# Cross-attention, pass 1: one projection product moved from after to before the scores of every fourth cycle

### What does this kernel compute?

```python
q = x @ Wq.T + bq
k = context @ Wk.T + bk
v = context @ Wv.T + bv
...
attn = jnp.einsum('bihd,bjhd->bhij', q, k) * SCALE    # 16 heads of 32, 512 queries, 8192 keys
attn = jax.nn.softmax(attn, axis=-1)
out = jnp.einsum('bhij,bjhd->bihd', attn, v)
```

### What was edited?

The numbers of products behind the scores of each four cycles were 4, 5, 4, 5, by whole-number division of 72 by 16; they become 4, 5, 5, 4. All 72 products keep their order.

```diff
         NPROD = 2 * G * KC * len(PASSES)
+
+        SHARE = (4, 5, 5, 4) * (CYCLES // 4)
+        assert sum(SHARE) == NPROD
         UNIT = KC * len(PASSES)
...
                             scores(c, s, b, 2 * y)
                             scores(c, s, b, 2 * y + 1)
                             if exists(left, 1):
-                                for k in range(y * NPROD // CYCLES, (y + 1) * NPROD // CYCLES):
+                                for k in range(sum(SHARE[:y]), sum(SHARE[:y + 1])):
                                     products(c + 1, 1 - s, k)
```

### What did one profiled run look like?

One profiled execution on the slowest core, in us unless ns is written; L12 is line 12 of the kernel. 1 busy time (PEld: TensorE's weight loads), 2 busy tenths in 40 slices (PEclk: granted clock), 3 DMA queues, 4 the chain that ended last, 5 costly groups with the idle time before them and its releaser, 6 DMA issues. The chain is left out here.

```text
span 2585.7 us, 38436 instructions
## 1 busy us (share of the span) xinstructions
PE 2372.3 (92%) x12100; PEld 1168.9 (45%) x12103; DVE 2267.8 (88%) x2233; ACT 1998.3 (77%) x2205; POOL 304.3 (12%) x318
## 2 busy tenths in 40 slices
PE   6999999979999994999999999999999997939696
PEld 3655555545555551333333333333333334723272
DVE  3799999999999997999999999999999996780487
ACT  3788888868888884898989898989899882348274
POOL 1122212222222201200000000000000002001000
PEclk9999999989999995999999999999999998969897
DMA  4334334333334324788878887888878774557000
GB/s 187 122 136 156 122 134 155 137 120 125 134 137 155 122 98 122 185 186 195 182 194 187 192 185 192 189 197 180 190 190 186 177 155 128 195 170 176 1 1 33
DMA packets 222990, 389.46 MB, mean 151 GB/s; under 512 B 22945, under 2 KB 121505, under 8 KB 213665
## 3 DMA queue, kind: packets, MB, share of 16 engines
q1 hardware_dynamic: 213680, 321.26, 41.3%
q0 software_dynamic: 9216, 67.11, 14.0%
HBM read 205.71 MB, written 115.47 MB: 124 GB/s over the span
## 5 line engine op out<-in xcount | busy, mean ns | idle before, releaser
L795 ACT ACTIVATE a_pr<-a_sps 128x1024 f32<-128x1024 f32 x1024 | 992.7, 1022 | 132.6 <-PE a_sps L714 131.1
L835 DVE TENSOR_TENSOR a_total<-a_pr,a_total 128x1024 f32<-128x1024 f32 x880 | 1015.4, 1227 | 35.7 <-ACT a_pr L795 34.9
L383 ACT ACTIVATE c_copied<-c_sps 128x1024 bf16<-128x1024 f32 x640 | 634.7, 1024 | 161.2 <-PE c_sps L442 147.3
L714 PE MATMUL a_sps<-a_qs,a_ks 98*128 98x512 f32 x2048 | 615.0, 422 | 15.6 <-DMA a_ks<-keys_low 11.3
L714 PEld LDWEIGHTS a_sps<-a_qs,a_ks 98*128 98x128 f32 x2048 | 345.9, 188 | 489.3 <-ACT a_pr L795 428.3
L727 PE MATMUL a_ops<-a_pr,a_v 128*32 128x512 f32 x4096 | 546.5, 606 | 0.1
L480 DVE TENSOR_REDUCE c_direct<-c_sps 128x2 f32<-128x1024 f32 x384 | 459.5, 1216 | 22.6 <-PE c_sps L442 21.2
L489 DVE TENSOR_TENSOR c_top<-c_copied,c_top 128x2048 bf16<-128x2048 bf16 x300 | 364.0, 1214 | 0.7 <-ACT c_copied L383 0.7
L416 PE MATMUL c_pps<-context_parts,context_wk 128*128 128x512 f32 x1152 | 335.2, 418 | 20.6 <-DVE c_kl L474 14.0
L422 PE MATMUL c_pps<-context_wv,context_parts 128*128 128x512 f32 x1152 | 336.0, 418 | 0.0
L442 PE MATMUL c_sps<-c_kh,context_qh 32*128 32x512 f32 x2048 | 292.4, 503 | 28.3 <-DVE c_direct L480 24.9
(11 more groups left out here) (195 smaller groups left out, 1342.0 us busy)
## 6 DMA issues: line engine op xcount, KB each, us to landing
a_ks<-keys_high SPq DMA_DIRECT2D x512, 128.0 KB, 3.3
a_last_total<-a_pr POOLq DMA_DIRECT2D x64, 1024.0 KB, 8.1
keys_high<-c_kh SPq DMA_DIRECT2D x32, 1024.0 KB, 4.4
keys_low<-c_kl SPq DMA_DIRECT2D x32, 1024.0 KB, 6.7
values<-c_vs SPq DMA_DIRECT2D x32, 1024.0 KB, 8.0
a_ks<-keys_low SPq DMA_DIRECT2D x256, 128.0 KB, 3.5
a_v<-values SPq DMA_DIRECT2D x128, 256.0 KB, 4.9
context_cx<-in_context SPq DMA_DIRECT2D x32, 768.0 KB, 4.2
```

Of the source, the lines that this page charges most:

```text
L383: act.activation(copied[:, a // 2 % 2, a % 2, :], s_ps[SLOTS[s * NS + n]][:, :, :].rearrange("p e k -> p (e k)"), ACT.Copy).then_inc(s_cop ...
L714: last = pe.matmul(s_ps[SLOTS[u]][:, e, :], ks[:, s, j, t * P:(t + 1) * P], qs[:, r, j, :], start=True, stop=True)
L795: act.activation(pr[:, place(u), :, :], s_ps[SLOTS[u]][:, :, :], ACT.Exp).then_inc(exp_done, 1)
L835: dve.tensor_tensor(part, pr[:, place(u), :, :], part, ALU.add).then_inc(summed, 1)
```

### How fast was the old version?

| what | value |
|---|---|
| time, median of 3 runs | 2586.35 us (2585.82 to 2586.7) |
| time of the profiled execution | 2587.63 us |
| its span | 2585.7 us |
| TensorE, VectorE, ScalarE busy in the span | 92%, 88%, 77% |
| score reductions on VectorE (L480), 384 of them | 459.5 us, 1216 ns each |
| merges on VectorE (L489), 300 | 364.0 us, 1214 ns each |
| copies of scores on ScalarE (L383), 640 | 634.7 us, 1024 ns each |
| VectorE idle ahead of L480, until scores came from TensorE | 21.2 us, 54 times |

### Did it help?

About level: a run takes 0.37% more time than it did.

The kernel with the change took 2596.8 us (median of 8 runs, 2593.03 to 2599.63) against 2586.8 us for the kernel before (8 runs, 2585.44 to 2590.81): the ratio is 1.0037, 95% interval 1.0026 to 1.0048. It is slower: by 10.0 us between the medians, by 0.37% in the ratio, which is estimated over the runs and need not be the quotient of the medians.

A forecast was written before the change was run, and what follows sets the result against it. VectorE was taken to set the pace in pass 1. A gain of at most 4.4 us at the ends of second chunks, less about 1.5 us of new merge waits, led to a forecast of 2583.5 us, range 2577 to 2590 us.

The forecast's parts named there:

- What bounds the stretch: Pass 1, 200 us stretch: VectorE sets the pace, busy for 196.54 us, ahead of TensorE's 195.50 us.
- Mostly absorbed, sum about zero: Fourth to sixth cycle: scores and copies up to 0.29 us later, but VectorE's merge and reduction hardly wait; sum about zero.
- new waits of the merges: VectorE's merges: small new waits, about 1.5 us taken off the gain.
- The size of the delay: Fourth cycle of every four: one moved product, 1.43/5 = 0.29 us, makes its scores that much later.
- The gain of 4.4 us at every second chunk: End of second chunks: moved product fills TensorE's 0.37 us idle gap; at most 15 x 0.29 = 4.4 us won.
- The strongest way to the other side: Late copies hold up VectorE once in eight cycles, 64 x 0.29 = 18.6 us, 2605 us; slower by over 0.2%: 0.19.

### Why was the prediction wrong?

The prediction was 2583.5 us, a small gain; measured were 2596.8 us, a loss of 10.0 us (ratio 1.0037, 1.0026 to 1.0048). A reminder of the words used here: pass 1 goes over the context in 32 chunks of 16 cycles; in a cycle TensorE makes the scores of two units, and ScalarE copies one of them or both; VectorE merges the copies two at a time, reduces the units that aren't copied, and once in four cycles computes the low part of the next chunk's keys (the low keys).

**The main cause.** The last merge of a chunk comes 0.37 us later, in the median of 28 of the 32 chunks. It needs ScalarE's copies of both score units of the chunk's last cycle, and VectorE reaches it with only the low keys and one 0.17 us instruction behind it. Before the change VectorE arrived about when the second copy was done: its idle time at that merge was 1.5 us in 28 chunks. After, it was 11.6 us. Delaying ScalarE's last two copies of each chunk by an extra ScalarE instruction, in the kernel before and with TensorE's order untouched, put the last merge late by the same 0.37 us, gave the same idle time there (11.6 us) and the kernel took 2593.32 us against 2586.41 us: 6.9 us of loss from the late copies alone. In its trace the 28 chunks took 6.7 us longer than before, and after the change 7.7 us longer.

**What bounds the stretch: right.** The prediction took VectorE to set the pace, and it does. Its idle time by place accounts for 7.2 us of the loss in 28 chunks, and its busy time did not change.

**"Mostly absorbed, sum about zero": the step that failed.** The prediction followed the late scores to the merge in the fourth cycle, which needs only the first of the two late copies, and to the reductions of the sixth cycle. Both hold: VectorE has no new wait there. It didn't follow them to the end of the chunk. The four cycles look alike, but VectorE's program does not: the merge of the two last copies follows the low keys at once at the chunk's end, while in the eighth cycle the same pair is merged only after a reduction of the next cycle. For new waits of the merges the prediction put down about 1.5 us; at the chunks' last merges alone they came to 10.0 us.

**The size of the delay: 0.29 us taken, 0.37 us measured.** One moved product is 0.29 us. With the change in the last four cycles of each chunk alone, the last merge came 0.24 us late; with the change in the other twelve alone, 0.15 us late; together not quite the sum. The second part is handed on by ScalarE: its late copies free a score buffer late, so that the second pair of scores two cycles on waits, and TensorE stays 0.15 us behind until the chunk's end, also in the trace in which the last four cycles were as before. In the trace after, at the fourteenth cycle:

```profile
629.52 2.86 ACT L386 ACTIVATE c_copied<-c_sps 128x1024 bf16<-128x1024 f32 x3
...
632.15 0.46 PEld L445 LDWEIGHTS c_sps<-c_kh,context_qh 32*128 32x128 f32 x4 [0.37 <-issue]
632.15 0.77 PE L445 MATMUL c_sps<-c_kh,context_qh 32*128 32x512 f32 x4
```

The third copy ends at 632.38 us, in the middle of the scores, which take 0.77 us in place of 0.50 us.

**The gain of 4.4 us at every second chunk: it got as far as TensorE and not to VectorE.** Scores that VectorE would get sooner behind every second chunk, since the moved product fills an idle gap of TensorE, were to save 15 x 0.29 us. The first two steps came true: in the median of 14 such chunks TensorE's gap ahead of the last cycle's second pair of scores shrank from 0.37 to 0.02 us, and the next chunk's first scores began 0.55 us after the start of the low keys, 0.26 us sooner than before (0.81 us). But then TensorE waits for a late copy to free a score buffer. In the trace after, at the start of the next chunk:

```profile
609.17 1.05 PE L445 MATMUL c_sps<-c_kh,context_qh 32*128 32x512 f32 x4
609.72 0.18 PEld L445 LDWEIGHTS c_sps<-c_kh,context_qh 32*128 32x128 f32 x2 [0.37 <-ACT c_copied L386]
```

These scores take 1.05 us in place of 0.50 us, and by the third cycle, where VectorE was to gain, the scores begin 0.16 us later than before (4.45 us after the low keys, 4.29 us before). VectorE's wait for the third cycle's scores did shrink, by 3.8 us in 28 chunks. But it shrank by 3.6 us as well in the kernel in which no product was moved and only ScalarE was made late. It shrinks because VectorE arrives later, and so it is the refund of part of the loss: a last merge that was 0.17 us late in each chunk, made so on ScalarE, cost nothing (2586.44 against 2586.37 us).

**The strongest way to the other side** was named as late copies that hold up VectorE by 0.29 us once in eight cycles, 18.6 us. It was that mechanism, once in sixteen cycles: 32 chunks, 0.37 us each, less some 0.14 us that come back. The prediction gave 0.19 to a loss of over 0.2%; it had looked for the hold-up at the fourth cycle's merge, which has none.

**How the rows would have told.** An idle time of zero doesn't say how far a wait is from starting. The page before has 0.7 us of idle time ahead of all 300 merges. What counts is the distance from the end of the copy to the start of its merge: 0.12 us at the chunk's end, in the median of the trace before (last copy done 0.68 us after the low keys' start, merge at 0.80 us), and 0.12 us is also the distance in the trace after, where this merge does wait for the copy; so there was no slack at all. The Trainium skill's "Perfetto Trace Analysis" (section "Optimization Strategy") advises to "find the gaps between slices on that engine" and the semaphore behind each. The trace after bears that out, with its 0.35 us gap ahead of the last merge; in the trace before there was no gap at this place to be found.

**What stays open.** VectorE's waits in the regular chunks make some 7 of the 10 us. The rest is not settled. In the trace after, the chunk behind the fold between the batches (there VectorE works on the maxima alone and TensorE idles for 13 us) took 32.8 us against 28.8 us. TensorE's clock was at its lower level for 23.9 us there in place of 13.7 us, and of these it worked for 13.2 and 5.2 us, the rest being its idle time. With products of constants in that gap the two kernels lay 7.4 us apart by their medians instead of 10.0 us, and 8.3 us instead of 9.6 us by their ratios; the kernel before gained nothing by them. Over all runs the mean granted clock points the same way: 0.956 to 0.959 in the eight runs after the change, 0.959 on average (0.957 to 0.961) in 48 runs of the kernel before. That the lower clock makes the time is not shown by it, nor why it would last longer after the change. Nor do two traces settle it: behind pass 1, where both kernels do the same work, the trace of after was 3.0 us shorter than that of before, and the eight traces range over 3.4 us there. It isn't known either why the kernel with the change in the first twelve cycles alone ran in two groups, near 2589 and 2595 us; the slower one had the lower mean clock.

### What carries over to other kernels?

Before work is moved ahead of a producer, follow its output to every consumer over the whole loop body, its end above all, where an engine's program departs from the pattern, and measure the slack of each (end of the producer to start of the consumer), not the idle time, which is zero as long as the slack is only just enough. When an experiment delays one thing, take the dose from the trace: here 0.17 us was refunded by a later wait nearly whole and 0.37 us only in part, and the smaller dose alone would have acquitted the right suspect.

### What did the runs show of the hardware?

TensorE's granted clock fell to the lower of its two levels, 1.2 GHz, within a gap of 13 us in which it idled between the batches, and it was still there when TensorE began again. Until it was back at 2.4 GHz TensorE worked for 5.2 us in the trace of before, for 13.2 us after the change, and for 3.2 to 6.8 us in the four traces of the experiments that left the gap empty; the chunk behind the gap took 28.8 us, 32.8 us, and 28.6 to 29.9 us in these. The four products in a cycle took 2.07 us at the lower level and 1.19 us at 2.4 GHz.
